# A small POOL instruction and a wait for it after every four gathers of a graph-network kernel

### What does this kernel compute?

```python
# L0: MLP over edges, segment mean
h = jnp.concatenate([x[row], edge_attr], axis=1)
h = jax.nn.elu(h @ W1a + b1a) @ W1b + b1b
agg = _segment_mean(h, col, x.shape[0])
...
# L1: two GAT layers (4 heads, then 1)
h = (x @ W).reshape(n, heads, out_c)
e = jax.nn.leaky_relu(a_src[src] + a_dst[dst], NEG_SLOPE)
m = jax.ops.segment_max(e, dst, num_segments=n)
p = jnp.exp(e - m[dst])
denom = jax.ops.segment_sum(p, dst, num_segments=n)
alpha = p / (denom[dst] + 1e-16)
msg = h[src] * alpha[:, :, None]
out = jax.ops.segment_sum(msg, dst, num_segments=n)
...
# L2: three SAGE layers
agg = jax.ops.segment_sum(h[edge_src], edge_dst, num_segments=n)
h_neigh = agg * inv_deg
return h @ Ws + h_neigh @ Wn + b
...
# L3: softmax aggregation per feature
m = node_feats[src] + edge_feats
mx = jax.ops.segment_max(m, dst, num_segments=n)
ex = jnp.exp(m - mx[dst])
denom = jax.ops.segment_sum(ex, dst, num_segments=n)
a = ex / denom[dst]
agg = jax.ops.segment_sum(m * a, dst, num_segments=n)
```

### Which lines change?

At the end of every group of gathers POOL writes zeros to one word in each of 128 partitions, with a semaphore increment, and waits for that semaphore before it goes on to the next group. The word is read by nobody. This is done 5 x 98 + 2 x 104 = 698 times.

```diff
+        pause_word = sb("pause_word", [P, 1])
...
+        paused = sem("paused")
...
             pool.wait_ge(src_ready, 1)
+            pauses = [0]
+
+            def pause_gathers():
+
+                pauses[0] += 1
+                pool.memset(pause_word[:, :], 0.0).then_inc(paused, 1)
+                pool.wait_ge(paused, pauses[0])
 
             def gather_blocks(k, freed, at, lag):
...
                             bass.IndirectOffsetOnAxis(src_block[:, block:block + 1], 0))\
                             .then_inc(ring_filled[j % n], 16)
+                    pause_gathers()
 
             def gather_steps(k):
...
                             bass.IndirectOffsetOnAxis(src_idx[:, step:step + 1], 0))\
                             .then_inc(batch_gathered[g // BATCH % 3], 16)
+                    pause_gathers()
 
             def gather_rows_of_pool():
...
                             bass.IndirectOffsetOnAxis(src_block[:, block:block + 1], 0)).then_inc(pool_gathered[q], 16)
+                    pause_gathers()
```

### What did one profiled run look like?

One profiled execution on the slowest core, in us unless ns is written; L12 is line 12 of the kernel. 1 busy time (PEld: TensorE's weight loads), 2 busy tenths in 40 slices (PEclk: granted clock), 3 DMA queues, 4 the chain that ended last, 5 costly groups with the idle time before them and its releaser, 6 DMA issues.

```text
span 4157.8 us, 47634 instructions
## 1 busy us (share of the span) xinstructions
PE 2394.5 (58%) x11144; PEld 1942.9 (47%) x11144; DVE 2092.3 (50%) x5026; ACT 1824.7 (44%) x4227; POOL 2647.1 (64%) x2793
## 2 busy tenths in 40 slices
PE   6777775445452444544555575556765555476774
PEld 4666653345452343433333365555544344365653
DVE  5888863456564454564222222222224443666668
ACT  2888863344332333425433354433153442344442
POOL 4777712777753777735777727777267776477771
PEclk9999997555555555555555577777865555788886
DMA  6555512333323333314556523333167777455551
GB/s 188 153 159 160 159 47 49 79 84 83 82 55 64 78 79 80 83 36 121 157 156 162 154 82 105 106 105 106 36 176 210 212 211 196 122 154 158 153 158 31
DMA packets 589262, 497.84 MB, mean 120 GB/s; under 512 B 73835, under 2 KB 530592, under 8 KB 588656
## 3 DMA queue, kind: packets, MB, share of 16 engines
q0 software_dynamic: 101696, 235.14, 22.7%
q1 hardware_dynamic: 484630, 254.57, 22.2%
q10 hardware_dynamic: 2684, 5.18, 0.4%
HBM read 426.04 MB, written 68.57 MB: 119 GB/s over the span
## 4 chain that ended last, share of the span: by engine, by line
POOL 48%; issue 19%; DVE 13%; PE 13%; DMA 5%; DVEq 2%; ACT 1%; ACTq 0%; POOLq 0%; SPq 0%
POOL big L584 25%; POOL big L597 14%; POOL y_sb L611 9%; PE ps L729 4%; DMA big<-table_sage,src_block 3%; DVE big L1337 3%; DVE h_sb L1365 2%; PE ps L886 2%; PE ps L653 2%; PE ps L667 2%; DVE ps L1357 1%; DMA big<-table_gat,src_idx 1%; PE ps L840 1%; DVEq L411 1%; PE ps L891 1%
## 5 line engine op out<-in xcount | busy, mean ns | idle before, releaser
L584 POOL DMA_INDIRECT big<-table_sage,src_block x1173 | 1109.5, 946 | 593.1 <-issue 345.7
L597 POOL DMA_INDIRECT big<-table_gat,src_idx x832 | 786.4, 945 | 493.0 <-issue 246.6
L1337 DVE TENSOR_TENSOR big<-big,ps 128x257 f32 (+3 forms) x1664 | 591.9, 356 | 215.0 <-issue 21.9
L611 POOL DMA_INDIRECT y_sb<-table_pool,src_block x391 | 378.9, 969 | 169.3 <-issue 118.9
L584 POOL DMA_INDIRECT big<-table_mlp,src_block x391 | 371.5, 950 | 166.3 <-issue 117.4
L1126 ACT ACTIVATE rows<-iota,dst_rel 128x128 f32<-128x128 f32 x768 | 243.6, 387 | 267.9 <-PE ps L886 176.5
L886 PE MATMUL ps<-big,rows 128*128 x864 | 198.1, 402 | 232.1 <-DMA big<-table_sage,src_block 226.2
L1337 DVE TENSOR_TENSOR y_sb<-y_sb,ps 128x128 f32 x416 | 119.5, 287 | 418.8 <-PE ps L891 372.5
L886 PEld LDWEIGHTS ps<-big,rows 128*128 128x128 f32 x864 | 171.0, 294 | 283.5 <-issue 283.3
L729 PE MATMUL ps<-w_sb,ea_sb 128*128 128x256 f32 x832 | 209.0, 395 | 124.5 <-DVE h_sb L1365 112.1
L1731 DVE TENSOR_TENSOR_SCAN big<-ps,big 128x512 f32<-128x512 f32 x98 | 125.4, 1280 | 285.1 <-PE ps L916 285.1
(11 more groups left out here) (294 smaller groups left out, 5717.1 us busy)
## 6 DMA issues: line engine op xcount, KB each, us to landing
big<-in_ea_blocks SPq DMA_DIRECT2D x194, 256.0 KB, 4.1
ea_sb<-in_ea_blocks SPq DMA_DIRECT2D x416, 64.0 KB
ea_sb<-rel_rows SPq DMA_DIRECT2D x208, 128.0 KB
prefix_blocks<-big SPq DMA_DIRECT2D x97, 256.0 KB, 2.4
big<-prefix_blocks SPq DMA_DIRECT2D x97, 256.0 KB, 4.2
below_blocks<-big SPq DMA_DIRECT2D x97, 256.0 KB, 2.7
rows<-in_ea_rows SPq DMA_DIRECT2D x97, 256.0 KB
big<-table_sage,src_block POOLq DMA_INDIRECT x1173, 2.8
```

What stands on the lines that cost most here:

```text
L584: pool.indirect_dma_start(ring[:, (block + RING_FIRST[k]) % (n * G), :], None, table[k], bass.IndirectOffsetOnAxis(src_block[:, block:bloc ...
L597: pool.indirect_dma_start(ring[:, step % GAT_RING, :], None, table[k], bass.IndirectOffsetOnAxis(src_idx[:, step:step + 1], 0))\
L611: pool.indirect_dma_start(pool_rows[q][:, i, :], None, table["pool"], bass.IndirectOffsetOnAxis(src_block[:, block:block + 1], 0)).then_in ...
L1337: dve.tensor_tensor(to, to, bank_of(j), ALU.add).then_inc(accumulated, 1)
```

### What were the times without the change?

| | |
|---|---|
| median of three runs | 4158.33 us |
| the profiled execution | 4159.68 us (span 4157.8 us) |
| POOL busy | 2647.1 us, 64% of the span |
| PE, DVE, ACT busy | 2394.5, 2092.3, 1824.7 us |
| mean granted TensorE clock | 0.688 |

### What happened to the run time?

New time over old: 1.0147, so slower.

The changed kernel takes 4221.79 us (median of 6 runs, 4217.3 to 4224.27) against 4159.42 us before (6 runs): 1.0147 times as long, 95% interval 1.0134 to 1.016, or 62 us more. Divided by 698 pauses it is 0.09 us a pause.

A forecast was written before the change was run, and what follows sets the result against it. The prediction took POOL's gathers to bound all seven passes; about 690 pauses on the path at 0.32 us each added 220 us to 4160 us, giving 4380 us, range 4240 to 4490.

The forecast's parts named there:

- The bound: All seven passes: POOL's gathers set the pace, 5.0 us a group, so anything POOL does between groups is added.
- The remark on `mlp`: `mlp` pass: 313 gathers in 400 us, 5.1 us a group, so its readers may hide a few microseconds.
- the price of a pause: Between groups on POOL: memset 0.10 us plus at most one more gather gap of 0.30 us; 0.32 us taken.
- The strongest way to the other side: Between gathers POOL is free 0.30 us; memset and semaphore fit inside, time stays 4160 us; within 0.2% given 0.05.
- The fall of the TensorE clock: In `mlp` and `pool`, lower matmul density could lower the clock, putting the range's upper end a little beyond 276 us.

### Why was the prediction too high?

**The bound was right.** The prediction said that POOL's gathers set the pace in all passes, so that what POOL does between groups is added to the end. Before, four gathers took 5.00 us; with the change 5.07 us, and the sum of POOL's added time (58 us) is the lengthening of the span (56.4 us). The direction, slower, followed from that.

**The remark on `mlp` misread the pace.** The prediction took the 313 gathers in 400 us of that pass for a slower pace set by the readers, which might hide a few microseconds. Before, the gathers of `mlp` too came every 1.25 us; the stretch holds one single wait, for the first places of the full ring:

```profile
99.98 0.95 POOL L584 DMA_INDIRECT big<-table_mlp,src_block  x1 [0.30 <-issue]
109.93 0.94 POOL L584 DMA_INDIRECT big<-table_mlp,src_block  x1 [9.00 <-DVE ps L1357]
111.18 0.95 POOL L584 DMA_INDIRECT big<-table_mlp,src_block  x1 [0.30 <-issue]
```

With the change that wait was 11.35 us, and nothing was hidden.

**The step that failed is the price of a pause.** It was put at 0.10 us (the memset alone) to 0.40 us (the memset and one more gap of a gather), with 0.32 us taken. It is 0.08 us, below even the lower end: behind the gather stands the memset with no idle time, 0.11 us, and then 0.27 us to the next gather, where there had been 0.30 us anyway. The 0.30 us between two gathers was read as something that a pause adds to, or repeats. It is a gap that is paid once per gather and in which a short instruction has room. With 690 pauses on the path 0.08 us give 55 us, not 220. The range also started above its own lowest price: 690 x 0.10 us over 4158 us is 4227 us, and it began at 4240; the measured 4221.79 us lies below both.

**The main cause of the 62 us is the open wait, not the memset.** With the same 698 memsets, and each wait put ahead of the next group's memset, where it is never open, the kernel took 4156.53 us against 4156.06 us before (ratio 0.999 to 1.0009). Memset and gap then made 0.12 + 0.19 = 0.31 us. The open wait lengthens the gap behind the memset to 0.27 us, and only so does the sum, 0.38 us, stand out over 0.30 us. Over the whole execution the idle time ahead of the gathers was 1404.2 us with the open waits and 1342.1 us with the closed ones: 62 us. What costs is that the wait is open, and not that a wait stands there: with the pause's wait moved away, POOL's wait for a free place in the ring, nearly always met already, stood between memset and gather and left the gap at 0.19 us. Where a memset happened to last 0.28 us, the gather came 0.02 to 0.03 us after it with the wait closed, and 0.27 us after one of 0.27 us with it open.

**With the wait closed, a one-word memset's own length cost nothing, up to 0.28 us.** A memset of 256 words, 0.33 us, with the wait closed cost 129 us (4285.27 us), for 0.33 us and the 0.16 us that stood behind it exceed 0.30 us. With the wait open it cost 205 us over the kernel before (4361.53 us). The Trainium skill (GPSIMD Engine Reference, section 2.1, Instruction dispatch) says that an instruction's completion holds back what waits on its semaphore, but not the next Pool instruction. The trace agrees for memset behind memset: two with one wait for both started 0.02 us apart and cost 9 us more than one (4231.05 against 4221.79 us). A gather behind the memset of 256 words nevertheless came 0.16 us after its end, which no run here explains.

**The strongest way to the other side was half true.** It had the memset and its semaphore fit whole into the 0.30 us, with 4160 us. The memset does; the wait for its end doesn't, by 0.08 us. No row before showed a POOL instruction behind a gather, and that gap of knowledge deserved a range that went down to 0.

**The fall of the TensorE clock,** which had widened the range upward, did not come in the two passes that it was feared for: in `mlp` the granted clock was 0.97 after 0.98 before (nearly all of it at the level of 2.4 GHz), in `pool` 0.83 after 0.84 before (a mix of 2.4 and 1.2 GHz), and over the whole execution 0.692 against 0.688.

**A smaller shift between the passes.** The gathers of the `pool` pass got shorter, 969 to 950 ns in the mean (378.9 to 371.5 us), and those of the GAT passes longer, 945 to 949 ns (786.4 to 789.4 us). Most gathers of the `pool` pass take 0.94 to 0.95 us in both kernels, but 59 of 391 took over 1 us before and 9 after. So that pass, from its first gather to its last, grew only from 497.8 to 498.6 us for its pauses, where `sage2` grew from 488.5 to 495.3 us. With the memsets and closed waits the mean of the `pool` pass stayed at 964 ns, so the memset alone does not shorten the gathers. What lengthens some of them was not tried.

### What carries over to other kernels?

An instruction's own length is not what it adds: first look at the gap that already stands where it goes. On a queue with a constant gap between instructions, a short instruction without an open wait can be free (here 0.12 us, under a gap of 0.30 us), while the wait for its own end pushes the next start behind it (0.08 us each time). So put such a wait where it has long been met, and where no row shows how two instructions follow one another, let the range go down to "it fits in the gap".

### What did the runs show of the hardware beside that?

- An open wait of POOL for its own memset took 0.06 us up to another memset, and, behind the memset of 256 words, 0.11 us more than a closed one up to a gather (0.27 against 0.16 us). The Trainium skill (Advanced Engine Details and Errata, Network/Comms) gives 50 to 100 ns for reading a semaphore's value from a sequencer on trn2; the 0.06 us lies in it and the 0.11 us just above it, and no run here separates the reading from the rest.
- Two memsets, each with its open wait, and then the ring's wait ahead of one gather made its gap 0.60 us; without the ring's wait they left it at 0.27 us.
- With a pause behind each gather, or two open waits at each group's end, 36 and 30 gaps of 1.0 to 1.9 us appeared, at nearly even distances within a pass. The profile's queue q14 of the kind "instruction" had 169 and 158 packets in those runs and 144 before; but the run with two memsets and one wait had 158 as well and no long gap, so the number of these packets alone does not bring them. Their cause is open.
